# A three-pass graph kernel on one core: the third pass with six chunks read back, weights on ScalarE and two column tiles

## The chip, the core and the metric

The kernel runs on one core of one Trainium2 chip. The metric is the device time in microseconds of one execution, median over three runs. TensorE (PE) multiplies, VectorE (DVE) and ScalarE (ACT) do elementwise work, GpSimd (POOL) issues the gathers, and SyncE (SP) issues most plain transfers.

## The reference, cut to what matters

Two graph layers over 12,500 nodes of 128 channels, each with a residual and a layer norm. The second layer takes the 412,500 edges sorted by destination:

```python
norm = dinv[row_f] * ew_f * dinv[col_f]
xt = x @ conv_w
msg = xt[row_f] * norm[:, None]
out = jax.ops.segment_sum(msg, col_f, num_segments=n)
return out + conv_b
```

`ew` comes from a small MLP on both end nodes of an edge, `deg` is the sum of the `ew_f` at each destination, and `dinv = 1 / sqrt(deg)`.

## The kernel before

Edges are cut into 404 groups of 1024 (`BATCH`), a group into 8 chunks (`UNITS`) of 128. All passes run over the groups with four slots (`SLOTS`), so that a group's buffers come free for the group four later. Destinations of one group lie in a window of 40 nodes (`WIN`), so a segment sum is a product with a one-hot matrix of 128 edges by 40 nodes, added to `acc` at the window's offset (`win_cur`).

The first pass computes the first layer. The second finds the edge weights: GpSimd gathers 8 chunks of table rows per group (`gather`, L620), and ScalarE stores the node rows of the first `KEPT` = 5 chunks to DRAM (`edge_rows`, L1070), since they lie in the second layer's order already. The third pass sums the messages. `KEPT` chunks of a group are read back by SyncE (L546), the other three gathered by GpSimd. Gathered rows come from `table2`, whose rows have been scaled by `dinv` of the source. Rows read back have not, so their `dinv` is looked up: the source index is split into a low part (7 bits) and a tile number. For each group of the third pass:

- SyncE (`load_idx`, `load_lows`): loads the gather indices, the rows read back, and the low parts of the group two later (`AHEAD`).
- VectorE (`low_one_hot`, L1557): a one-hot of the low parts of the group two later, 640 columns of bf16.
- TensorE (`look_up`, L916): five chunks times three bf16 parts of `dinv`, which gives 98 candidates for each edge.
- VectorE (`weigh`, for the next group): makes the one-hot (L1226), selects `dinv` from the candidates (L1569, once per chunk), multiplies it with the edge weight (L1576), scales the whole one-hot of 8 x 40 columns by it (L1579).
- ScalarE (`copy_meta`, L1089 and L1090): copies the weights of the gathered chunks, and weights and tile numbers of the kept ones, once the sums of the group before have been added.
- TensorE (`weighted_sums`, L927): eight float32 products, 128 edges by 40 nodes against 128 channels, in one accumulation; each float32 product is two records in the trace.
- ScalarE (L1101) copies the sums to `sums_sb`, TensorE turns them (`turn_sums`, L935), VectorE adds them to `acc` (`add_sums`, L1587).

Nothing plans this order: each engine runs its own loop in the order in which it is written, and semaphores hold it back. `s_gathered` and `p2.rows_full` say that rows have landed, `p2.onehot` that the scaled one-hot is ready, `p2.used` that the weighted sums of a slot are done, `s_copied`, `s_turned` and `p2.added` follow the sums, and `s_found` and `s_sel` the look-ups.

Of the kernel before, what the change touches and what calls it, by code (L numbers as in the profile page):

```python
# [38 lines left out]
AHEAD = 2  # L39
KEPT = 5  # L40
KEPT_EDGES = P * KEPT
# [22 lines left out]
def graph_kernel(nc, x, src, dst, W1, b1, W2, mlp_w1, mlp_b1, mlp_w2, mlp_b2, conv_w, conv_b, out):  # L64
# [41 lines left out]
    with ctx:  # L106
# [3 lines left out]
        def sem(name):  # L110
            return ctx.enter_context(nc.semaphore(name))
# [117 lines left out]
        o4 = o3 + KEPT * NT  # L229
        sums_sb = scratch[0:WIN, o4:o4 + 2 * C].rearrange("w (b c) -> w b c", b=2)  # L230
        assert o4 + 2 * C <= 5 * BLK

# [165 lines left out]
        s_meta = sem("p2_kept_meta_ready")  # L398
        s_copied = sem("p2_sums_copied")
        s_turned = sem("p2_sums_turned")  # L400
        s_gathered = sems("p2_rows_gathered", SLOTS)
# [31 lines left out]
        def candidates(q, u):  # L433

            return psum[:, 4 + q, u * NT:(u + 1) * NT]

        assert KEPT * NT <= 512

# [229 lines left out]
        def _(pe):  # L668
# [251 lines left out]
            def weighted_sums(c, s):  # L920

                pe.wait_ge(p2.rows_full[s], (c + 1) * 16)
                pe.wait_ge(s_gathered[s], (c + 1) * (16 * (UNITS - KEPT)))
                pe.wait_ge(p2.onehot, c * SLOTS + (s + 1))
                pe.wait_ge(s_copied, c * SLOTS + (s + 1))
                for u in range(UNITS):
                    last = nc.tensor.matmul(psum[0:WIN, s, 0:C], onehot[:, s, u, :], rows2[:, s, u, :],  # L927
                                            start=(u == 0), stop=(u == UNITS - 1))
                last.then_inc(p2.used, 1)

            def turn_sums(c, s):
                pe.wait_ge(s_copied, c * SLOTS + (s + 1 + SLOTS))
                pe.wait_ge(p2.added, c * SLOTS + (s + 3))
                pe.sem_inc(s_gate)
                nc.tensor.transpose(psum[:, 6 + s % 2, 0:WIN], sums_sb[:, s % 2, :], ident[0:WIN, 0:WIN])\  # L935
                    .then_inc(s_turned, 1)

            pe.sem_inc(s_turned, 2)
            for j in range(AHEAD):
                look_up(0, j - AHEAD)  # L940
# [19 lines left out]
        def _(act):  # L960
# [127 lines left out]
            def copy_meta(at, m):  # L1088
                nc.scalar.activation(weight[:, m % SLOTS, KEPT:UNITS], meta[:, 1, bass.ds(at + KEPT, UNITS - KEPT)], ACT.Copy)  # L1089
                nc.scalar.activation(kept_meta[:, m % SLOTS, :, :], meta[:, 1:3, bass.ds(at, KEPT)],  # L1090
                                     ACT.Copy).then_inc(s_meta, 1)

            copy_meta(0, 0)
            with act.Fori(0, end, NB) as c0, act.Fori(0, NB) as b:
                c = c0 + b
                for s in range(SLOTS):
                    act.wait_ge(p2.added, c * SLOTS + (s + 2))
                    copy_meta(b * (SLOTS * UNITS) + (s + 1) * UNITS, s + 1)
                    act.wait_ge(p2.used, c * SLOTS + (s + 1 + SLOTS))
                    act.wait_ge(s_turned, c * SLOTS + (s + 1))  # L1100
                    nc.scalar.activation(sums_sb[:, s % 2, :], psum[0:WIN, s, 0:C], ACT.Copy).then_inc(s_copied, 1)  # L1101

# [5 lines left out]
        def _(dve):  # L1108
# [112 lines left out]
            def window(b, s):  # L1221
                return dve.value_load(win_cur[0:1, bass.ds(b * SLOTS + s, 1)], min_val=0, max_val=NPAD)

            def make_onehot(b, s):
# [321 lines left out]
            wait_table2(dve)  # L1546
            dve.wait_ge(s_s2c, NBLK)
            dve.sem_inc(p2.added, SLOTS)
            dve.sem_inc(s_look, SLOTS)
# [10 lines left out]
            def weigh(c, b, m):  # L1560

                s = m % SLOTS

                make_onehot(b, m).then_inc(p2.chain, 1)
# [8 lines left out]
                w = window(b, m - 1) if m else None  # L1573
# [29 lines left out]
            end_pass(p2, 1)  # L1603


# [50 lines left out]
```

## Time and profile before

| | us |
|---|---|
| median of three runs | 8486.6 |
| the three runs | 8485.9, 8486.6, 8494.12 |
| profiled execution | 8485.29 |
| its span | 8483.5 |
| busy in the span: GpSimd, TensorE, VectorE, ScalarE | 6307.2, 6187.0, 4596.3, 2554.9 |

The span runs from the first to the last instruction of the profiled execution. Busy time overlaps between engines, so it doesn't add up to the span; which engine sets the pace has to be read pass by pass. The granted clock is TensorE's, as a share of 2.4 GHz. [...]

### The profile page before, as it was taken

How to read it: one execution, taken by the hardware profiler on the slowest of the kernel's cores; microseconds unless marked ns; L12 is line 12 of the kernel's file. 1: busy time of each engine (PE TensorE's matmuls, PEld its weight loads, DVE VectorE, ACT ScalarE, POOL GpSimd, SP SyncE). 2: the span in 40 equal slices, each digit the busy share in tenths (PEclk: the TensorE clock that was granted, in tenths of full speed). 3: DMA queues.
4: the chain of work that ended last, by engine and by line, in shares of the span. 5: the costliest groups of instructions: out<-in, count | busy, mean ns of one | idle time of the engine just before them, and what ended most of it. 6: DMA issues, size and time to landing. Idle time of an engine off the chain costs nothing.

```text
span 8483.5 us, 215056 instructions
## 1 busy us (share of the span) xinstructions
PE 6187.0 (73%) x64860; PEld 5347.6 (63%) x64860; DVE 4596.3 (54%) x19938; ACT 2554.9 (30%) x6005; POOL 6307.2 (74%) x6512
## 2 busy tenths in 40 slices
PE   4999998898896666666666666666666667777776
PEld 4888887787886555555555555555555556666665
DVE  7777777777777333333333333333333377777777
ACT  3444444444444222222222222222222211111112
POOL 6777777777774777777777777777777777777775
PEclk7999999999998555555555555555555589999999
DMA  3222222222226444444444444444444466666664
GB/s 114 61 61 61 60 60 60 61 61 60 61 60 146 113 114 113 113 112 113 114 113 113 112 113 114 112 113 113 113 114 112 109 174 178 177 178 178 177 178 137
DMA packets 903948, 942.65 MB, mean 111 GB/s; under 512 B 301996, under 2 KB 744230, under 8 KB 903658
## 3 DMA queue, kind: packets, MB, share of 16 engines
q0 software_dynamic: 261520, 544.21, 23.2%
q1 hardware_dynamic: 353577, 254.51, 10.7%
q10 hardware_dynamic: 288818, 143.56, 6.0%
q8 instruction: 14, 0.23, 0.0%
q14 instruction: 19, 0.16, 0.0%
HBM read 769.12 MB, written 175.69 MB: 111 GB/s over the span
## 4 chain that ended last, share of the span: by engine, by line
POOL 51%; issue 28%; PE 11%; DVE 6%; DMA 2%; DVEq 2%; ACT 1%; POOLq 0%; SPq 0%; ACTq 0%
POOL arena L620 44%; POOL arena L632 6%; PE psum L798 4%; PE psum L748 3%; PE psum L734 2%; DVE arena L1300 1%; DVEq L1312 1%; DMA arena<-in_x_dram,idx 1%; PE psum L758 1%; DVE arena L1299 1%; DVE acc L1322 1%; ACT y_all L1029 0%; ACT arena L994 0%; PE psum L726 0%; DVE acc L1136 0%
## 5 line engine op out<-in xcount | busy, mean ns | idle before, releaser
L620 POOL DMA_INDIRECT arena<-table,idx x4444 | 4264.2, 960 | 1382.2 <-issue 1353.4
L632 POOL DMA_INDIRECT arena<-in_x_dram,idx x1944 | 1884.3, 969 | 620.6 <-issue 593.2
L862 PE MATMUL psum<-ident,arena 128*40 128x128 f32 x3248 | 760.6, 414 | 1177.5 <-DVE arena L1226 1177.5
L1491 DVE TENSOR_TENSOR arena<-psum,arena 128x512 f32<-128x512 f32 x404 | 279.4, 692 | 2246.8 <-DMA arena<-table,idx 2239.7
L994 ACT ACTIVATE arena<-psum 128x294 bf16<-128x294 f32 x2608 | 1087.0, 417 | 1312.9 <-PE psum L734 1177.0
L870 PE MATMUL psum<-arena 40*128 40x64 f32 x6464 | 1399.7, 407 | 0.4
L798 PE MATMUL psum<-arena,y_all 128*128 128x96 bf16 x15876 | 1391.8, 211 | 0.0
L870 PEld LDWEIGHTS psum<-arena 40*128 40x128 f32 x6464 | 1344.8, 316 | 44.5 <-ACT arena L1062 14.2
L862 PEld LDWEIGHTS psum<-ident,arena 128*40 128x40 f32 x3248 | 436.4, 144 | 1378.8 <-issue 1225.6
L798 PE MATMUL psum<-arena 128*128 128x96 bf16 x7938 | 1267.3, 211 | 0.0
L798 PEld LDWEIGHTS psum<-arena,y_all 128*128 128x128 bf16 x15876 | 1162.3, 101 | 38.3
L927 PE MATMUL psum<-arena 128*40 128x128 f32 x6464 | 775.9, 273 | 409.0 <-DMA arena<-table,idx 220.4
L927 PEld LDWEIGHTS psum<-arena 128*40 128x40 f32 x6464 | 680.9, 117 | 445.4 <-issue 443.1
L1067 ACT ACTIVATE arena<-arena 128x512 f32<-128x512 f32 x404 | 254.5, 630 | 2247.6 <-DVE arena L1491 2247.6
L734 PE MATMUL psum<-arena 128*128 128x294 bf16 x2608 | 776.1, 298 | 190.0 <-DVE arena L1300 169.6
L798 PEld LDWEIGHTS psum<-arena 128*128 128x128 bf16 x7938 | 840.2, 106 | 24.2
L1299 DVE TENSOR_SCALAR arena<-arena 128x128 bf16<-128x128 f16 x2608 | 703.6, 270 | 210.5 <-PE psum L734 208.6
L1300 DVE TENSOR_SCALAR arena<-arena 128x294 bf16<-128x294 f16 x2608 | 817.2, 315 | 0.0
L879 PEld LDWEIGHTS psum<-arena 128*1 128x1 f32 x6464 | 411.8, 117 | 444.9 <-DVE arena L1510 418.3
L879 PE MATMUL psum<-arena 128*1 128x40 f32 x6464 | 494.1, 264 | 261.4 <-DVE arena L1510 253.6
L748 PE MATMUL psum<-arena 128*128 128x40 f32 x3888 | 514.2, 282 | 51.6 <-DMA arena<-in_x_dram,idx 34.5
L748 PEld LDWEIGHTS psum<-arena 128*128 128x128 f32 x3888 | 482.5, 194 | 104.9 <-issue 92.8
(223 smaller groups left out, 7343.4 us busy)
## 6 DMA issues: line engine op xcount, KB each, us to landing
edge_rows<-arena ACTq DMA_DIRECT2D x404, 320.0 KB, 2.9
arena<-edge_rows SPq DMA_DIRECT2D x404, 320.0 KB
arena<-table,idx POOLq DMA_INDIRECT x4444
arena<-src_lo SPq DMA_DIRECT2D x406, 160.0 KB
arena<-in_x_dram,idx POOLq DMA_INDIRECT x1944
arena<-x_pad SPq DMA_DIRECT2D x162, 64.0 KB
x_part<-arena ACTq DMA_DIRECT2D x162, 64.0 KB
table<-arena SPq DMA_DIRECT2D x14, 672.0 KB, 4.9
```

The lines of the kernel that those rows point to most:

```text
L620: pool.indirect_dma_start(out=place[:, s, u, :], out_offset=None, in_=table, in_offset=bass.IndirectOffsetOnAxis(idx[:, s, u:u + 1], 0)).t ...
L632: pool.indirect_dma_start(out=rows0[:, k % SLOTS0, u, :], out_offset=None, in_=x, in_offset=bass.IndirectOffsetOnAxis(idx0[:, q:q + 1], 0) ...
L734: nc.tensor.matmul(psum[:, j % RING, 0:HALF * SPAN], lo_at[:, j % RING, :], hot[:, j % RING, :], start=True, stop=True).then_inc(s_built, 1)
L748: last = nc.tensor.matmul(psum[:, 6, g * WIN:(g + 1) * WIN], rows0[:, k % SLOTS0, u, :], onehot0[:, k % SLOTS0, u, :], start=False, stop=( ...
L798: last = nc.tensor.matmul(psum[:, 4, 0:DCH * SPAN], x_parts[i % 3][:, hi * C:(hi + 1) * C], cnt[:, hi, :], start=(ph == 0 and i == 0), sto ...
L862: last = nc.tensor.transpose(oh_psum(at % 2)[:, u * P:(u + 1) * P], onehot[:, at, u, :], ident[:, :])
L870: last = nc.tensor.matmul(psum[:, 4 + s % 2, u * H:(u + 1) * H], oh_t[:, s % 2, u, :], d_win[:, s, :], start=True, stop=True)
L879: last = nc.tensor.matmul(psum[0:1, 6 + s % 2, 0:WIN], ew[:, s, u:u + 1], onehot[:, s, u, :], start=(u == 0), stop=(u == UNITS - 1))
L927: last = nc.tensor.matmul(psum[0:WIN, s, 0:C], onehot[:, s, u, :], rows2[:, s, u, :], start=(u == 0), stop=(u == UNITS - 1))
L994: nc.scalar.activation(cnt[:, half * HALF:(half + 1) * HALF, j * SPAN:(j + 1) * SPAN], psum[:, j % RING, 0:HALF * SPAN].rearrange("p (h d) ...
L1299: nc.vector.tensor_scalar(lo_at[:, j % RING, :], counter[:, 0:P], key_lo[:, j:j + 1], None, ALU.is_equal)
L1300: nc.vector.tensor_scalar(hot[:, j % RING, :], counter[:, half * n:(half + 1) * n], key[:, j:j + 1], None, ALU.is_equal).then_inc(s_hot, 1)
```

## The change

`KEPT` goes from 5 to 6: six chunks of each group are stored in the second pass and read back in the third, and two are gathered. The look-ups get a sixth chunk, and their candidates spread over two PSUM banks for each of two groups.

The scaling of the one-hot moves from VectorE to ScalarE (`scale`): eight activations of 128x40, one per chunk, in place, with the edge's weight as a scale from an SBUF column. VectorE signals the weights with a new semaphore (`s_wt`). ScalarE's loop copies metadata two groups ahead, without the wait for `p2.added`, then copies the sums, then scales the next group's one-hot.

The weighted sums put even chunks into columns 0 to 39 and odd chunks into columns 64 to 103 of the array (`tile_position`), in two accumulations side by side in one PSUM bank; banks 0 and 1 take turns. The copy to `sums_sb` takes all 104 rows, and the turn is now a product with a stacked identity (`stacked`), which also adds the two halves. Rows 40 to 63 are zeroed once before the pass.

VectorE adds the sums of a group one group later; the last of each four is added in its own iteration.

```diff
-KEPT = 5
+KEPT = 6
+TILE = 64
+TILES = 2
...
-            return psum[:, 4 + q, u * NT:(u + 1) * NT]
+            return psum[:, 2 + 2 * q + u // 3, (u % 3) * NT:(u % 3 + 1) * NT]
...
-                pe.wait_ge(s_copied, c * SLOTS + (s + 1))
+                pe.wait_ge(s_copied, c * SLOTS + (s + 3))
                 for u in range(UNITS):
-                    last = nc.tensor.matmul(psum[0:WIN, s, 0:C], onehot[:, s, u, :], rows2[:, s, u, :],
-                                            start=(u == 0), stop=(u == UNITS - 1))
+                    o = u % TILES * TILE
+                    last = nc.tensor.matmul(psum[o:o + WIN, s % 2, 0:C], onehot[:, s, u, :], rows2[:, s, u, :],
+                                            start=(u < TILES), stop=(u >= UNITS - TILES), tile_position=(0, o))
                 last.then_inc(p2.used, 1)
...
-                nc.tensor.transpose(psum[:, 6 + s % 2, 0:WIN], sums_sb[:, s % 2, :], ident[0:WIN, 0:WIN])\
-                    .then_inc(s_turned, 1)
+                nc.tensor.matmul(psum[:, 6 + s % 2, 0:WIN], sums_sb[:, s % 2, :], stacked[0:TALL, :],
+                                 start=True, stop=True).then_inc(s_turned, 1)
...
+            def scale(count, s):
+                act.wait_ge(s_wt, count)
+                for u in range(UNITS):
+                    last = nc.scalar.activation(onehot[:, s, u, :], onehot[:, s, u, :], ACT.Copy, scale=weight[:, s, u:u + 1])
+                last.then_inc(p2.onehot, 1)
+
             copy_meta(0, 0)
+            copy_meta(UNITS, 1)
+            scale(1, 0)
             with act.Fori(0, end, NB) as c0, act.Fori(0, NB) as b:
                 c = c0 + b
                 for s in range(SLOTS):
-                    act.wait_ge(p2.added, c * SLOTS + (s + 2))
-                    copy_meta(b * (SLOTS * UNITS) + (s + 1) * UNITS, s + 1)
+                    copy_meta(b * (SLOTS * UNITS) + (s + AHEAD) * UNITS, s + AHEAD)
                     act.wait_ge(p2.used, c * SLOTS + (s + 1 + SLOTS))
                     act.wait_ge(s_turned, c * SLOTS + (s + 1))
-                    nc.scalar.activation(sums_sb[:, s % 2, :], psum[0:WIN, s, 0:C], ACT.Copy).then_inc(s_copied, 1)
+                    nc.scalar.activation(sums_sb[:, s % 2, :], psum[0:TALL, s % 2, 0:C], ACT.Copy).then_inc(s_copied, 1)
+                    scale(c * SLOTS + (s + 2), (s + 1) % SLOTS)
...
                 nc.vector.tensor_tensor(weight[:, s, 0:KEPT], dinv_src[:, s, :], kept_meta[:, s, 0, :], ALU.mult)\
-                    .then_inc(p2.chain, 1)
-                dve.wait_ge(p2.chain, c * (2 * SLOTS) + (2 * m + 2))
-                nc.vector.tensor_tensor(onehot[:, s, :, :], onehot[:, s, :, :],
-                                        weight[:, s, :].unsqueeze(2).to_broadcast([P, UNITS, WIN]),
-                                        ALU.mult).then_inc(p2.onehot, 1)
+                    .then_inc(s_wt, 1)
...
                         w = weigh(c, b, s + 1)
-                        add_sums(c, w, s)
+                        if s:
+                            add_sums(c, w, s - 1)
+                    add_sums(c, load_offset(b, SLOTS - 1), SLOTS - 1)
```

ScalarE's instructions for one group of the third pass's loop, before: metadata of the next group, then the sums (`p2_slot_used` is `p2.used`).

```order
L1089 ISA [waits p2_sums_added]
L1089 ACTIVATE arena<-meta 128x3
L1090 ISA
L1090 ACTIVATE arena<-meta 128x10
L1099 REGISTER_ALU
L1101 ACTIVATE arena<-psum 40x128 [waits p2_sums_turned,p2_slot_used]
```

The same place in the changed kernel, whose line numbers are its own: `copy_meta` is L1100 and L1101, the copy of the sums L1119, `scale` L1107.

```order
L1100 ISA
L1100 ACTIVATE arena<-meta 128x2
L1101 ISA
L1101 ACTIVATE arena<-meta 128x12
L1117 REGISTER_ALU
L1119 ACTIVATE arena<-psum 104x128 [waits p2_sums_turned,p2_slot_used]
L1105 REGISTER_ALU
L1107 ACTIVATE arena<-arena 128x40 [waits p2_weights_ready]
L1107 ACTIVATE arena<-arena 128x40 x7
```

The wait for the added sums is gone from the metadata copies, and eight scalings stand behind the copy of the sums.

VectorE's instructions for one group of the loop before (third of four), from the one-hot of low parts to the add:

```order
L1557 TENSOR_SCALAR arena<-arena,lane 128x640
L1226 ISA
L1226 TENSOR_TENSOR arena<-meta,iota_cur 128x320
L1569 SCALAR_TENSOR_TENSOR arena<-tile_no,arena,psum 128x98 x5
L1222 ISA
L1222 TENSOR_LOAD win_cur
L1222 ISA x2
L1574 REGISTER_ALU
L1576 TENSOR_TENSOR arena<-arena 128x5
L1578 REGISTER_ALU
L1579 TENSOR_TENSOR arena<-arena 128x320
L1587 ISA
```

The fourth group of the four in the changed kernel (L1581 is the one-hot of low parts, L1592 a selection, L1599 the weight, L1606 the add):

```order
L1581 TENSOR_SCALAR arena<-arena,lane 128x768
L1249 ISA
L1249 TENSOR_TENSOR arena<-meta,iota_cur 128x320
L1592 SCALAR_TENSOR_TENSOR arena<-tile_no,arena,psum 128x98 x6
L1244 ISA
L1244 TENSOR_LOAD win_cur
L1597 REGISTER_ALU
L1599 TENSOR_TENSOR arena<-arena 128x6
L1606 ISA
L1606 TENSOR_TENSOR acc<-acc,psum 128x40
L1244 ISA
L1244 TENSOR_LOAD win_cur
```

The scaling has left VectorE, and a second offset is loaded in the fourth group, with a second add behind it; the first group of the four has none.

## Rows read from the trace of the kernel before

**Rows 1.** The page, 40 slices of the span.

```profile
POOL 6777777777774777777777777777777777777775
PEclk7999999999998555555555555555555589999999
```

**Rows 2.** Source line L1587: min/median/max ns, first and last start in us.

```profile
L1587 DVE TENSOR_TENSOR acc<-acc,psum x404: 195/197/199, 6847.1 to 8411.8; 128x40 f32 x135
```

**Rows 3.** Windows: PE, PEld, DVE, ACT, POOL busy us; clock, DMA share, GB/s.

```profile
3150.00:6780.00 3630.00, 2349.29 (x14504) 1964.83 (x14501) 1198.45 (x3261) 917.34 (x1268) 2743.08 (x2901) 0.52 0.41 113
6847.00:8412.00 1565.00, 1159.81 (x12897) 1013.70 (x12896) 1128.67 (x6047) 205.91 (x1207) 1189.98 (x1202) 1.00 0.61 177
```

**Rows 4.** Groups by line, third pass: busy us, mean ns, then idle us before.

```profile
L620 POOL DMA_INDIRECT arena<-table,idx x1202 | 1190.0, 990 | 366.3 <-issue 366.3
L927 PE MATMUL psum<-arena 128*40 128x128 f32 x6448 | 772.3, 273 | 404.8 <-DMA arena<-table,idx 220.4 <-issue 183.7 <-DVE arena L1579 0.6
...
L916 PE MATMUL psum<-arena 128*128 128x98 bf16 x6045 | 341.0, 207 | 0.0
...
L1090 ACT ACTIVATE arena<-meta 128x10 f32 x402 | 82.5, 205 | 0.0
```

**Rows 5.** Timeline of one group: start us, us, instruction [idle before, releaser].

```profile
7510.78 0.38 DVE L1557 TENSOR_SCALAR arena<-arena,lane 128x640 bf16<-128x640 bf16 x1
7511.08 0.48 DVE L1226 TENSOR_TENSOR arena<-meta,iota_cur 128x320 f32<-128x320 f32 x1
...
7511.44 1.68 PEld L927 LDWEIGHTS psum<-arena 128*40 128x40 f32 x16 [1.03 <-issue]
7511.47 1.91 PE L927 MATMUL psum<-arena 128*40 128x128 f32 x16 [0.94 <-DMA arena<-table,idx]
7511.48 0.31 DVE L1569 SCALAR_TENSOR_TENSOR arena<-tile_no,arena,psum 128x98 f32<-128x98 f32 x1
...
7512.78 0.17 DVE L1576 TENSOR_TENSOR arena<-arena 128x5 f32<-128x5 f32 x1
7512.98 0.49 DVE L1579 TENSOR_TENSOR arena<-arena 128x320 f32<-128x320 f32 x1
...
7513.31 0.85 PE L916 MATMUL psum<-arena 128*128 128x98 bf16 x15
7513.42 0.27 ACT L1101 ACTIVATE arena<-psum 40x128 f32<-40x128 f32 x1 [3.23 <-PE psum L927]
...
7513.59 0.20 ACT L1089 ACTIVATE arena<-meta 128x3 f32 x1
7513.70 0.21 ACT L1090 ACTIVATE arena<-meta 128x10 f32 x1
...
7514.09 0.25 PE L935 MATMUL psum<-ident,arena 40*128 40x40 f32 x1
...
7514.48 0.20 DVE L1587 TENSOR_TENSOR acc<-acc,psum 128x40 f32 x1 [1.01 <-PE psum L935]
...
7515.26 1.91 PE L927 MATMUL psum<-arena 128*40 128x128 f32 x16 [0.92 <-issue]
```

**Rows 6.** Groups by line, second pass, GpSimd.

```profile
L620 POOL DMA_INDIRECT arena<-table,idx x2901 | 2743.3, 946 | 883.7 <-issue 883.7
```

**Rows 7.** DMA queues in the third pass: packets, MB, share of 16 engines.

```profile
q1 hardware_dynamic: 172656, 197.30, 43.3%
q0 software_dynamic: 38496, 78.92, 18.0%
```

**Rows 8.** ScalarE with pointers: source lines (min/median/max ns), timeline of L1029.

```profile
L1074 ACT ACTIVATE arena<-arena,w_all x404: 300/301/303, 2756.2 to 6786.1; 128x8 f32<-128x8 f32 x135
...
L1029 ACT ACTIVATE y_all<-arena x196: 477/478/495, 2639.3 to 8479.5; 128x128 f32<-128x128 f32 x196
...
8424.28 2.80 ACT L1029 ACTIVATE y_all<-arena 128x128 f32<-128x128 f32 x7 [13.31 <-DVE arena L1437]
```

**Rows 9.** Groups by line, 6700 to 8483 us: kept indices before the pass.

```profile
L1538 DVE TENSOR_SCALAR meta<-meta 128x2020 int32<-128x2020 int32 x1 | 1.2, 1235 | 0.0
```

More of the change, by code:

```diff
@@ L229, in graph_kernel @@
         o4 = o3 + KEPT * NT
-        sums_sb = scratch[0:WIN, o4:o4 + 2 * C].rearrange("w (b c) -> w b c", b=2)
-        assert o4 + 2 * C <= 5 * BLK
+        TALL = (TILES - 1) * TILE + WIN
+        sums_sb = scratch[0:TALL, o4:o4 + 2 * C].rearrange("w (b c) -> w b c", b=2)
+        o5 = o4 + 2 * C
+        stacked = scratch[:, o5:o5 + WIN]
+        assert o5 + WIN <= 5 * BLK
         taken0 = [0]
@@ L399, in graph_kernel @@
         s_copied = sem("p2_sums_copied")
+        s_wt = sem("p2_weights_ready")
+        s_stack = sem("p2_stacked_identity")
         s_turned = sem("p2_sums_turned")
@@ L433, in candidates @@
         def candidates(q, u):
-            return psum[:, 4 + q, u * NT:(u + 1) * NT]
-        assert KEPT * NT <= 512
+            return psum[:, 2 + 2 * q + u // 3, (u % 3) * NT:(u % 3 + 1) * NT]
+        assert 3 * NT <= 512 and KEPT <= 6
         def degrees(sp, p, row, n):
@@ L934, in turn_sums @@
                 pe.sem_inc(s_gate)
-                nc.tensor.transpose(psum[:, 6 + s % 2, 0:WIN], sums_sb[:, s % 2, :], ident[0:WIN, 0:WIN])\
-                    .then_inc(s_turned, 1)
+                nc.tensor.matmul(psum[:, 6 + s % 2, 0:WIN], sums_sb[:, s % 2, :], stacked[0:TALL, :],
+                                 start=True, stop=True).then_inc(s_turned, 1)
             pe.sem_inc(s_turned, 2)
+            pe.wait_ge(s_stack, 1)
+            for q in range(2):
+                nc.tensor.matmul(psum[:, q, 0:C], zeros[:, :], zeros[:, :], start=True, stop=True)
             for j in range(AHEAD):
@@ L1222, in window, with load_offset @@
                 return dve.value_load(win_cur[0:1, bass.ds(b * SLOTS + s, 1)], min_val=0, max_val=NPAD)
+            def load_offset(b, s):
+                return nc.values_load(win_cur[0:1, bass.ds(b * SLOTS + s, 1)], engines=[mybir.EngineType.DVE], min_val=0,
+                                      max_val=NPAD, skip_runtime_bounds_check_because="windows are kept within 0 and NPAD")
             def make_onehot(b, s):
@@ L1547, in _ @@
             dve.wait_ge(s_s2c, NBLK)
+            nc.vector.tensor_tensor(stacked, ident[:, 0:WIN], ident[:, TILE:TILE + WIN], ALU.add).then_inc(s_stack, 1)
             dve.sem_inc(p2.added, SLOTS)
@@ L1562, in weigh @@
                 s = m % SLOTS
-                make_onehot(b, m).then_inc(p2.chain, 1)
+                make_onehot(b, m)
                 dve.wait_ge(s_meta, c * SLOTS + (m + 1))
@@ L1572, in weigh @@
                 last.then_inc(s_sel, 1)
-                w = window(b, m - 1) if m else None
+                w = load_offset(b, m - 2) if m >= 2 else None
                 dve.wait_ge(s_sel, c * SLOTS + (m + 3))
                 nc.vector.tensor_tensor(weight[:, s, 0:KEPT], dinv_src[:, s, :], kept_meta[:, s, 0, :], ALU.mult)\
-                    .then_inc(p2.chain, 1)
-                dve.wait_ge(p2.chain, c * (2 * SLOTS) + (2 * m + 2))
-                nc.vector.tensor_tensor(onehot[:, s, :, :], onehot[:, s, :, :],
-                                        weight[:, s, :].unsqueeze(2).to_broadcast([P, UNITS, WIN]),
-                                        ALU.mult).then_inc(p2.onehot, 1)
+                    .then_inc(s_wt, 1)
                 return w
@@ L1600, in _ @@
                         w = weigh(c, b, s + 1)
-                        add_sums(c, w, s)
+                        if s:
+                            add_sums(c, w, s - 1)
+                    add_sums(c, load_offset(b, SLOTS - 1), SLOTS - 1)
                 next_round()
             end_pass(p2, 1)
+            dve.wait_ge(p2.onehot, end * SLOTS + 1)
             n2 = [0]
```

## The prediction

> **What bounds the kernel now.** I first read the 40 slices of the page [rows 1]. GpSimd is busy all along, and TensorE stands near its full clock in the last fifth. That fifth is the third pass, the only place that the change rebuilds. Its length: the add into `acc` (L1587) runs 404 times, from 6847.1 to 8411.8 us [rows 2], so a group takes (8411.8 - 6847.1) / 403 = 3.88 us and the pass some 1568 us. The windows [rows 3] set both passes side by side: in the third, the granted clock is 1.00 (2.4 GHz), TensorE is busy 1159.8 of 1565 us (0.74), ScalarE 206 us, the DMA engines 0.61.
>
> The groups by line [rows 4] name the bound. GpSimd: (1190.0 busy + 366.3 "issue") / 1202 gathers = 1.295 us a gather, and three are 3.88 us, the whole period. It waits for nothing else, so the third pass is bound by GpSimd issuing gathers. The timeline of one group [rows 5] shows the rest in step: VectorE has 1.0 us of idle time before its add, TensorE 0.9 us before the weighted sums, ScalarE over 3 us. The second pass is bound by the same engine: 2743.3 + 883.7 us over 2901 gathers fill 3627 of its 3630 us [rows 6].
>
> **The change part by part.** *Six chunks read back.* One gather of three goes, on 404 groups: GpSimd needs 2 x 1.295 = 2.59 us a group, so up to 404 x 1.29 = 521 us comes free. The question is what ends later than 2.59 us.
>
> *The queues.* SyncE's queue took 0.433 and GpSimd's 0.180 of the DMA engines' time [rows 7], 1.68 and 0.70 us a group. Rows read back and low indices both grow by 6/5, gathers shrink to 2/3: 2.02 + 0.47 = 2.5 us. This stays under the period found below, and the four slots give each load some three groups to land. In the second pass the store grows from 320 to 384 KB; GpSimd sets the pace there and waits for nothing else, so I take 0; ten microseconds would be a delay of 0.025 us on each of 404 groups.
>
> *VectorE.* In [rows 5] the step from the `lo_hot` compare to the one-hot is 0.30 us, from there to the first selection 0.40, five selections to the weight 5 x 0.24 + 0.10, weight to scaling 0.20, scaling 0.49. The scaling goes, one selection of 0.24 comes, the compare grows by a fifth: 0.34 + 0.40 + 1.54 + 0.20 + 0.20 for the add = 2.7 us. Not the bound either.
>
> *TensorE.* The weighted sums are 16 records of 0.273 us [rows 4] that end 1.91 us after the first starts, so one starts every (1.91 - 0.27) / 15 = 0.109 us [rows 5]. Look-ups grow from 15 to 18 records: (0.85 - 0.21) / 14 = 0.046 us apart [rows 4, 5], and three more make 0.14 us; the turn, which starts 0.78 us after them now, will start 0.92 after, and stays one product of 0.25. No row shows two column tiles at work. The bounds for the 16 records are 1.91 us (the tiles take turns) and, if records of different tiles run side by side, half the spacing: 0.27 + 15 x 0.055 = 1.09. The look-up row is the nearest sign of how fast pairs of weight load and product can be issued: 0.046 us apart, faster than the 0.055 needed. I take 1.09 us. Drains between the two ways of using the array would add to it; nothing here prices them, and they lie in the range.
>
> The Trainium skill speaks on both sides. "TensorE: Matmul & The Clock Gate", Part 3, gives 2.38x for three column tiles; by that, 16 records in two tiles would come near 1.09 us. The same part says that a weight load overlaps running products only where the row group differs, and column tiles share theirs; the trace contradicts it, since L927's loads and products already overlap within one row group [rows 5].
>
> *ScalarE.* Eight activations of 128x40 with a weight pointer are added per group. Nearest rows: 0.205 us for 10 elements and 0.27 for 128, without a pointer [rows 4, 5]; 0.301 us for 8 elements with one pointer (L1074); and seven activations with two pointers (L1029) in 2.80 us at 0.478 each, so that each starts 0.09 us before the last ends [rows 8]. One activation: 0.301 + 32 x 0.0006 = 0.32 us; eight: 7 x (0.32 - 0.09) + 0.32 = 1.93 us. Bounds: below, 8 x 0.13 + 0.1 = 1.1 (starts 0.11 us apart as between the two metadata copies, plus 0.02 for elements); above, without overlap, 8 x 0.32 = 2.56. I take 1.93, nearest to the rows with pointers. ScalarE's work is then 0.3 + 0.27 + 1.93 = 2.5 us.
>
> By the page "ScalarE: Activation LUTs" of the Trainium skill (section "What ACT_TABLE_LOAD costs": 186 ns plus 0.833 per element, 93 per pointer, 93 of overlap) the eight would be 7 x 0.219 + 0.312 = 1.85 us, and the total some 30 us less than mine.
>
> *The new ring.* No engine alone needs more than 2.7 us (TensorE: 1.09 to the look-ups, 0.92 to the turn, 0.25), but the order on ScalarE closes a ring. Within one iteration it copies the sums of group s, which waits for `p2.used`, and only behind that scales group s+1, for which the weighted sums of s+1 wait (`p2.onehot`). So a period is all of these in series: weighted sums 1.09, signal to ScalarE 0.04 to 0.11 (0.04 in the group shown; 0.06), from the copy's start to that of the next activation 0.17, scaling 1.93, signal back and first weight load 0.10 (estimate: that wake-up once more plus the 0.03 from load to product). Sum: 1.09 + 0.06 + 0.17 + 1.93 + 0.10 = **3.35 us**. Metadata copies (0.3 us) hide beside the weighted sums, look-ups and turn beside the scaling.
>
> *The added late sums.* VectorE no longer waits for the turn of the present group, except at each fourth: there it adds group 3 at once, before the next selections. Count from the end of weighted sums 3: the turn starts at +0.85 and ends at +1.10, add starts +1.24, compare +1.4, one-hot +1.7, selections +2.1, weight +3.7, ready at +3.9. ScalarE asks for it one period and 0.23 us later, at +3.58. So 0.3 us every fourth group: 0.08 a group, **3.43 us**.
>
> *Setup.* Two instructions over the kept indices take 1.2 us each for 2020 columns [rows 9] and get 2424: 0.25 us more each. Two zero products and the stacked identity are small beside that; together +1 us.
>
> Sum: 404 x (3.88 - 3.43) = 182 us less, 1 more: 8485.3 - 181 = 8304 for an execution like the profiled one, which stands 1.3 us under the median: **8305 us**.
>
> **The rivals.** *The tiles take turns* (other side). Then the ring is 1.91 + 2.26 = 4.17 us, over the 3.88 of now: + 0.29 x 404 = 117, **8605 us**. The ring turns against the change as soon as weighted sums take over 3.88 - 2.26 = 1.62 us. For it: no row shows two products side by side, both tiles write one PSUM bank and stream float32. Against it: the narrow spacing of the look-ups, the overlap of loads and products.
>
> *Partly side by side*, with weighted sums of 1.3 to 1.6 us (drains, loads in the way): 3.56 to 3.86 us a group plus up to 0.05, **8355 to 8480 us**.
>
> *The clock falls.* TensorE's busy share goes from 0.74 to (1.09 + 0.92 + 0.25) / 3.43 = 0.66, and the second pass, with 2349 of 3630 us busy (0.65), stands at 0.52 of the clock [rows 3]. At 1.2 GHz the spacings double: 2.0 + 1.85 + 0.5 = 4.35 us of TensorE work with nothing left to idle, a ring of 2.0 + 2.26 = 4.26. Period 4.35: **8675 us**. Against it: the same share means half the work at the second pass' clock, the gaps here stay near 1.2 us where they are 0.9 now, and the fall would fill TensorE up again.
>
> *Scaling dearer or cheaper.* 2.56 us gives a ring of 3.98 us (**8525 us**); 1.1 us would leave the ring at 2.5, with VectorE's selections and the fourth group as the bound near 3.0 (8130 us). Both ends are far: the rows with pointers leave some 0.1 us around 1.93, 40 us in all.
>
> **How the numbers follow.** Full overlap of the tiles, clock kept: 0.70, 8220 to 8380 us. Partly side by side: 0.10. Turns: 0.10. Clock: 0.07. Dearer scaling: 0.03. Predicted is the first, 8305. It holds 0.80 together with the second, so the range is 8220 to 8480. A change under 0.2% (17 us) can't be told from none: 0.03 of the partial case lies there. Faster 0.77, same 0.03, slower 0.20.
>
> **What would show it.** Right: ScalarE's copy waits for the weighted sums (1.1 us from first start to last end), eight scalings 0.23 us apart follow, TensorE waits for the last of them with "ACT" as releaser, GpSimd idles 0.8 us a group, the period is 3.4 us with a longer one every fourth. Wrong: weighted sums of 1.9 us (turns), a granted clock under 1 in the last slices, GpSimd still gap-free (then the ring isn't the bound), or TensorE waiting for the read-back rows or gathers.

## The result and the profile after

| | us |
|---|---|
| median of three runs, before and after | 8486.6, 8423.1 |
| the three runs after | 8417.6 to 8429.26 |
| ratio of after to before | 0.9923, 95% interval 0.99 to 0.9945 |
| span of the profiled execution, before and after | 8483.5, 8415.8 |

The change gains 64 us of the 182 that were forecast. The direction and the range were right, the size was not.

The 40 slices after, to be held against [rows 1]:

```profile
POOL 6777777777775777777777777777777755555554
PEclk7999999999998555555555555555555579898898
```

GpSimd's busy share falls to a half in the last fifth, as forecast. The clock row is new: in the slices of the third pass it goes between 8 and 9 where it was 9 throughout. The source line of the add (kernel after: min/median/max ns, first and last start) and the window over the third pass (columns as in [rows 3]):

```profile
L1606 DVE TENSOR_TENSOR acc<-acc,psum x404: 195/197/200, 6857.4 to 8345.1; 128x40 f32 x135
```

```profile
6853.00:8345.00 1492.00, 1021.58 (x14541) 889.62 (x14536) 1050.01 (x6451) 905.10 (x4439) 777.32 (x803) 0.89 0.67 194
```

The pass is 1487.7 us from first to last add, against 1564.7 [rows 2]: 77 us less, 3.69 us a group. It starts 10 us later. The second pass has its old pace (10.00 us a group in both profiles), and the delay is there when the last gather of the first pass starts, at 2594.2 us before and 2603.7 after. That pass has the same code. In the profiles below this gather starts at 2593.9 us in the kernel with five chunks, and between 2597.9 and 2605.4 in all that have six. So the delay goes with the sixth chunk and isn't shown to be scatter; how `KEPT` could act there was not tried.

Groups by line from 6830 to 8360 us, to be held against [rows 4]:

```profile
L627 POOL DMA_INDIRECT arena<-table,idx x808 | 791.2, 979 | 716.6 <-DMA idx<-meta 572.9 <-issue 143.7
L1107 ACT ACTIVATE arena<-arena 128x40 f32<-128x40 f32 x3240 | 748.7, 316 | 93.5 <-DVE arena L1599 87.5 <-issue 6.1
...
L935 PE MATMUL psum<-arena 128*40 128x128 f32 x6464 | 489.6, 299 | 472.9 <-ACT arena L1107 472.9
L923 PE MATMUL psum<-arena 128*128 128x98 bf16 x7308 | 457.1, 223 | 0.0
...
L943 PE MATMUL psum<-arena 104*128 104x40 f32 x808 | 174.9, 305 | 0.0
```

Eight scalings at 0.316 us, weighted sums that wait 473 us in all for L1107, the scaling; GpSimd waits 573 us for its indices, which are loaded once a slot is free. The timeline of one group at the full clock shows the ring (columns as in [rows 5]):

```profile
7520.29 1.07 PE L935 MATMUL psum<-arena 128*40 128x128 f32 x16 [1.18 <-ACT arena L1107]
...
7521.30 0.98 PE L923 MATMUL psum<-arena 128*128 128x98 bf16 x18
7521.40 0.28 ACT L1119 ACTIVATE arena<-psum 104x128 f32<-104x128 f32 x1 [1.17 <-PE psum L935]
...
7521.58 1.85 ACT L1107 ACTIVATE arena<-arena 128x40 f32<-128x40 f32 x8
...
7522.12 0.38 PE L943 MATMUL psum<-arena 104*128 104x40 f32 x2
...
7523.32 0.19 ACT L1100 ACTIVATE arena<-meta 128x2 f32 x1
...
7523.67 1.07 PE L935 MATMUL psum<-arena 128*40 128x128 f32 x16 [1.18 <-ACT arena L1107]
```

Weighted sums of 1.07 us, 0.04 us to the copy, 0.18 to the first scaling, 1.85 for the eight, 0.24 to the next weighted sums: 3.38 us. All 16 records take 1.07 us where they took 1.91 [rows 5], so the two column tiles do run side by side. No drain shows between tiled and untiled products: the look-ups start 0.06 us before the last record ends, as they did before (0.07).

The fourth group of four. VectorE adds its sums at once (the second L1606 in a row), and so the weights of the group two later come late. The weighted sums in the listing are those of the fourth group, of the next one, which is on time, and of the one that waits:

```profile
7523.67 1.07 PE L935 MATMUL psum<-arena 128*40 128x128 f32 x16 [1.18 <-ACT arena L1107]
...
7525.50 0.38 PE L943 MATMUL psum<-arena 104*128 104x40 f32 x2
...
7526.02 0.20 DVE L1606 TENSOR_TENSOR acc<-acc,psum 128x40 f32 x1 [1.70 <-PE psum L943]
...
7526.43 0.42 DVE L1581 TENSOR_SCALAR arena<-arena,lane 128x768 bf16<-128x768 bf16 x1 [0.22 <-issue]
...
7526.94 1.07 PE L935 MATMUL psum<-arena 128*40 128x128 f32 x16 [1.06 <-ACT arena L1107]
...
7528.71 0.17 DVE L1599 TENSOR_TENSOR arena<-arena 128x6 f32<-128x6 f32 x1
...
7528.91 1.86 ACT L1107 ACTIVATE arena<-arena 128x40 f32<-128x40 f32 x8 [0.50 <-issue]
...
7530.90 1.07 PE L935 MATMUL psum<-arena 128*40 128x128 f32 x16 [1.76 <-ACT arena L1107]
```

From the end of the fourth group's weighted sums (7524.74) to the wake-up of the scaling are 4.17 us; I had 3.9. The turn is two records now and ends 0.04 us later than I had it, and the compare starts 0.41 us behind the add instead of 0.16. ScalarE was ready at 7528.3, so 0.6 us are lost, not 0.3, and TensorE idles 1.76 us before the next weighted sums.

TensorE alone, 14 us later, from the group before such a wait on:

```profile
7540.96 1.07 PE L935 MATMUL psum<-arena 128*40 128x128 f32 x16 [1.06 <-ACT arena L1107]
...
7544.92 1.07 PE L935 MATMUL psum<-arena 128*40 128x128 f32 x16 [1.76 <-ACT arena L1107]
7545.93 1.55 PE L923 MATMUL psum<-arena 128*128 128x98 bf16 x18
7547.28 0.61 PE L943 MATMUL psum<-arena 104*128 104x40 f32 x2
7548.31 1.94 PE L935 MATMUL psum<-arena 128*40 128x128 f32 x16 [0.41 <-ACT arena L1107]
7550.17 1.65 PE L923 MATMUL psum<-arena 128*128 128x98 bf16 x18
...
7552.55 1.94 PE L935 MATMUL psum<-arena 128*40 128x128 f32 x16 [0.31 <-ACT arena L1107]
...
7556.67 1.07 PE L935 MATMUL psum<-arena 128*40 128x128 f32 x16 [0.21 <-ACT arena L1107]
```

Behind the idle 1.76 us that end at 7544.92 the weighted sums still take 1.07 us. Then the look-ups take 1.55 us (0.98 above), the next weighted sums 1.94 and the turn 0.61, 1.6 to 1.8 times their time at the full clock: the clock has fallen to its lower level (1.2 GHz). The next groups are 4.24 us apart, and TensorE has 0.3 us of idle time left. Then the clock is back, and the cycle starts again: it falls anew at 7576.8 us. A window clock of 0.89 means 0.11 x 2 x 1492 = 328 us at the half clock.

### The profile page after: what moved, and what is told of

The parts are those of the page before. It is cut to its first block, busy times and chain, and to the rows that moved or that the text cites. A ratio compares the mean times of both kernels' runs of the same rounds, so it can differ in the third digit from the quotient of the medians.

```text
span 8415.8 us, 220341 instructions
## 1 busy us (share of the span) xinstructions
PE 6049.0 (72%) x66486; PEld 5226.7 (62%) x66486; DVE 4514.3 (54%) x20344; ACT 3255.6 (39%) x9247; POOL 5895.8 (70%) x6108
## 4 chain that ended last, share of the span: by engine, by line
POOL 48%; issue 25%; PE 11%; DVE 7%; ACT 6%; DMA 1%; DVEq 1%; POOLq 0%; ACTq 0%; SPq 0%
POOL arena L627 35%; POOL arena L639 12%; ACT arena L1107 5%; PE psum L935 4%; DVE arena L1592 2%; PE psum L805 2%; PE psum L755 2%; PE psum L923 1%; DMA arena<-in_x_dram,idx 1%; PE psum L741 1%; DVE arena L1249 1%; DVE arena L1323 1%; DVEq L1335 0%; ACT y_all L1040 0%; DVE acc L1155 0%
## 5 line engine op out<-in xcount | busy, mean ns | idle before, releaser
L627 POOL DMA_INDIRECT arena<-table,idx x4040 | 3849.1, 953 | 1717.4 <-issue 1127.9
L935 PE MATMUL psum<-arena 128*40 128x128 f32 x6464 | 489.6, 299 | 472.9 <-ACT arena L1107 472.9
L1107 ACT ACTIVATE arena<-arena 128x40 f32<-128x40 f32 x3240 | 748.7, 316 | 93.5 <-DVE arena L1599 87.5
L1592 DVE SCALAR_TENSOR_TENSOR arena<-tile_no,arena,psum 128x98 f32<-128x98 f32 x2430 | 608.1, 314 | 201.8 <-PE psum L923 195.6
L935 PEld LDWEIGHTS psum<-arena 128*40 128x40 f32 x6464 | 379.5, 127 | 516.3 <-issue 516.3
```

The lines of the kernel that those rows point to most:

```text
L627: pool.indirect_dma_start(out=place[:, s, u, :], out_offset=None, in_=table, in_offset=bass.IndirectOffsetOnAxis(idx[:, s, u:u + 1], 0)).t ...
L935: last = nc.tensor.matmul(psum[o:o + WIN, s % 2, 0:C], onehot[:, s, u, :], rows2[:, s, u, :], start=(u < TILES), stop=(u >= UNITS - TILES) ...
L1107: last = nc.scalar.activation(onehot[:, s, u, :], onehot[:, s, u, :], ACT.Copy, scale=weight[:, s, u:u + 1])
L1592: last = nc.vector.scalar_tensor_tensor(picked[:, u, :], tile_no[:, :], kept_meta[:, s, 1, u:u + 1], candidates(m % 2, u), ALU.is_equal, A ...
```

## The experiments

Pass lengths here run from the first to the last add of the third pass. 403 groups divide them, and 404 in the three kernels with all sums late, which add 405 times. The ratio is to the kernel before as it ran beside each on the same chip; its median there was 8485.7 to 8487.6 us. "Half the scalings" leaves four of eight chunks unscaled, so its result is wrong; it serves for timing alone.

| kernel | median us | ratio to before (95%) | pass us | us a group | clock in the pass |
|---|---|---|---|---|---|
| before | 8486.6 | | 1564.7 | 3.88 | 1.00 |
| the change | 8423.1 | 0.9923 (0.99 to 0.9945) | 1487.7 | 3.69 | 0.89 |
| all sums late | 8278.8 | 0.9754 (0.9738 to 0.977) | 1353.2 | 3.35 | 1.00 |
| filler products | 8338.1 | 0.9824 (0.9807 to 0.984) | 1409.2 | 3.50 | 1.00 |
| one tile | 8618.2 | 1.0156 (1.0139 to 1.0173) | 1687.4 | 4.19 | 1.00 |
| scaling on VectorE | 8201.8 | 0.9663 (0.9647 to 0.968) | 1271.5 | 3.16 | 1.00 |
| half the scalings | 8115.2 | 0.9563 (0.9547 to 0.9579) | 1196.9 | 2.97 | 0.95 |
| scaling on VectorE, one tile | 8247.4 | 0.972 (0.9703 to 0.9736) | 1321.4 | 3.28 | 1.00 |
| scaling on VectorE, all sums late | 8149.9 | 0.9603 (0.9587 to 0.9619) | 1228.1 | 3.04 | 1.00 |
| scaling first, all sums late | 8300.5 | 0.9778 (0.9761 to 0.9794) | 1376.4 | 3.41 | 0.96 |
| five chunks | 8457.3 | 0.9966 (0.9954 to 0.9979) | 1535.7 | 3.81 | 0.87 |
| six chunks alone | 8268.9 | 0.9741 (0.9725 to 0.9758) | 1348.3 | 3.35 | 1.00 |

### All sums one group late

```diff
-                        if s:
-                            add_sums(c, w, s - 1)
-                    add_sums(c, load_offset(b, SLOTS - 1), SLOTS - 1)
+                        add_sums(c, w, s - 1)
...
+            add_sums(end, wl, -1)
```

The offsets come from `win_late`, the list of windows shifted by one, whose first entry points past the nodes; PSUM bank 7 is zeroed for the first add.

> The changed kernel, but the sums of every group are added one group later, the fourth of four too (its offset comes from a list shifted by one). In the changed kernel a full-clock group takes 3.385 us, the first of each four 3.961, and the mean over the pass is 3.70 us because the granted clock is at half for 22% of it. Theory 1, the wait at each fourth group makes the gap in TensorE's work after which its clock falls: both go, 404 x 3.385 = 1368 us for the pass, some 126 us less than the changed kernel, about 8297 us, clock 1.00 in the pass. Theory 2, the clock falls because TensorE has too little work on the whole: the clock stays near 0.89, only the wait goes, 46 us less, about 8377 us. Theory 3, the wait is not the fourth group's but a transfer's: no change, 8423 us.

Measured: 8278.8 us. The adds and the pass' window:

```profile
L1613 DVE TENSOR_TENSOR acc<-acc,psum x405: 195/197/200, 6854.4 to 8207.6; 128x40 f32 x135
```

```profile
6854.00:8207.00 1353.00, 893.18 (x14542) 775.08 (x14536) 1071.11 (x6456) 893.29 (x4438) 788.13 (x805) 1.00 0.74 214
```

Theory 1 has forecast the time and the clock. The clock is 1.00 over the pass, although TensorE is busy for less of it than before: 893 of 1353 us (0.66), before 0.74. Taken alone, the run still leaves theory 2 a way out. Where the clock was full, TensorE was busy for 0.62 of the time in the change (all such time from 6870 to 8000 us), so the late sums also gave it more work per unit of time. The comparison behind the next run closes it. The ring is left alone: 3.35 us a group, as forecast.

### Filler products behind the turn

```diff
                     turn_sums(c, s)
+                    for _ in range(8):
+                        nc.tensor.matmul(psum[:, (s + 1) % 2, 256:384], zero16[:, 0:P], zero16[:, 0:128], start=True, stop=True)
```

> The changed kernel with eight products of zeros (128x128 bf16, about 0.4 us) behind each turn of the sums, into unused columns of a PSUM bank: TensorE's idle time before the next weighted sums is 1.18 us, so they fit. Theory 1 and 2, 80 us of the pass are lost to the half clock, and the clock follows TensorE's work: clock 1.00, about 8343 us, the first of each four groups still 3.96 us. Rival, the slow groups are slow for another reason than the clock (the index transfers for which GpSimd waits): no gain, 8423 us or more.

Measured: 8338.1 us. The adds and the window:

```profile
L1608 DVE TENSOR_TENSOR acc<-acc,psum x404: 195/197/201, 6856.3 to 8265.5; 128x40 f32 x135
```

```profile
6856.00:8265.00 1409.00, 1067.07 (x17715) 927.05 (x17709) 1046.03 (x6436) 902.73 (x4426) 767.08 (x800) 1.00 0.71 205
```

The clock stays up, the first of each four groups still takes 3.96 us (median by position), the others 3.39, 3.38 and 3.26. So the falls of the clock cost 1487.7 - 1409.2 = 78 us. The wait at the fourth group costs 1409.2 - 1353.2 = 56 us, and 59 once the one interval more of the late sums (3.35 us) is taken off.

What TensorE did before a fall can be read in all kernels, from 6870 to 8000 us. In the change the clock falls 29 times, each time 0.2 to 1.5 us behind an idle stretch of 1.75 to 1.93 us. Its 23 stretches of over 2 us (up to 2.67) all come right behind the clock's return: they follow from a fall and don't cause it. Not every wait brings a fall, since there are 76 stretches of over 1.7 us.

Longest idle stretch and falls in the others: before 1.58 us (once) and 0; all sums late 1.21 and 0; filler 1.49 and 0; scaling on VectorE 1.49 and 0; six chunks alone 0.79 and 0; half the scalings 1.91 and 32; scaling first 1.90 and 27; five chunks 3.02 and 35. The longest stretch alone doesn't decide: scaling on VectorE has 88 stretches between 1.4 and 1.49 us and no fall, while the falls of scaling first come behind stretches of 1.21 to 1.64 us (median 1.46), and its stretches of 1.9 us behind the falls. The mean busy share doesn't decide either. Where the clock is full, it is 0.62 in the change, 0.66 with all sums late, 0.74 before and 0.76 with half the scalings, whose clock falls all the same. One of that kernel's stretches at the full clock, 64.22 of 84 us busy, with a fall at 7424.3 us, 0.3 us behind an idle stretch of 1.62 us:

```profile
7339.00:7423.00 84.00, 64.22 (x1049) 55.64 (x1046) 75.08 (x465) 40.70 (x202) 57.78 (x59) 1.00 0.86 252
```

So removing or filling the wait removes the falls in this kernel; what decides between a wait that brings one and a wait that doesn't stays open.

### One column tile

```diff
-TILES = 2
+TILES = 1
...
-            nc.vector.tensor_tensor(stacked, ident[:, 0:WIN], ident[:, TILE:TILE + WIN], ALU.add).then_inc(s_stack, 1)
+            nc.vector.tensor_copy(stacked, ident[:, 0:WIN]).then_inc(s_stack, 1)
```

> The changed kernel with all eight products in one column tile: weighted sums of 1.91 instead of 1.07 us. Ring theory (copy of the sums and eight scalings stand behind the weighted sums, the next weighted sums behind them): 3.385 + 0.84 = 4.22 us a group, no extra wait at the fourth, clock 1.00; 404 x 4.22 = 1706 us for the pass, about 8635 us. Rival, the weighted sums stand beside the work that sets the period: at most 50 us more than 8423.

Measured: 8618.2 us, 4.19 us a group. The ring is longer by just what the weighted sums are longer (1.91 - 1.07 = 0.84; 4.19 - 3.35 = 0.84). They stand in the ring, and this was the forecast of the rival in which the tiles take turns: 4.17.

A stretch of its timeline:

```profile
7503.25 1.91 PE L935 MATMUL psum<-arena 128*40 128x128 f32 x16 [1.05 <-ACT arena L1107]
...
7505.19 0.27 ACT L1119 ACTIVATE arena<-psum 40x128 f32<-40x128 f32 x1 [2.00 <-PE psum L935]
...
7505.37 1.85 ACT L1107 ACTIVATE arena<-arena 128x40 f32<-128x40 f32 x8
...
7507.35 1.83 PE L935 MATMUL psum<-arena 128*40 128x128 f32 x15 [0.94 <-ACT arena L1107]
```

### The scaling back on VectorE

```diff
-                    .then_inc(s_wt, 1)
+                    .then_inc(p2.chain, 1)
+                dve.wait_ge(p2.chain, c * (2 * SLOTS) + (2 * m + 2))
+                nc.vector.tensor_tensor(onehot[:, s, :, :], onehot[:, s, :, :],
+                                        weight[:, s, :].unsqueeze(2).to_broadcast([P, UNITS, WIN]),
+                                        ALU.mult).then_inc(p2.onehot, 1)
...
-                    scale(c * SLOTS + (s + 2), (s + 1) % SLOTS)
```

> The changed kernel with the scaling of the one-hot back on VectorE, as one instruction of 128x320; six chunks, two tiles and the late sums stay. Ring theory: without the scalings behind the copy the ring is open, and VectorE's own work is the bound, 2.7 + 0.49 = 3.2 us a group: 404 x 3.25 = 1313 us, about 8245 us, faster than the changed kernel by 180 us. Rival, VectorE's load was what had to shrink and the move to ScalarE is what brings the gain: 0.49 us a group more, 8500 us or above.

Measured: 8201.8 us, 221 us under the change.

A stretch of its timeline:

```profile
7500.33 1.07 PE L935 MATMUL psum<-arena 128*40 128x128 f32 x16 [0.80 <-DVE arena L1600]
...
7501.52 0.28 ACT L1118 ACTIVATE arena<-psum 104x128 f32<-104x128 f32 x1 [2.52 <-PE psum L935]
...
7502.57 0.54 DVE L1600 TENSOR_TENSOR arena<-arena 128x320 f32<-128x320 f32 x1
...
7503.04 0.18 DVE L1608 TENSOR_TENSOR acc<-acc,psum 128x40 f32 x1
...
7503.37 1.07 PE L935 MATMUL psum<-arena 128*40 128x128 f32 x16 [0.83 <-DVE arena L1600]
```

Its window:

```profile
6853.00:8124.00 1271.00, 891.93 (x14472) 768.22 (x14470) 1200.26 (x6835) 201.64 (x1206) 782.11 (x801) 1.00 0.79 227
```

The copy of the sums and the scaling no longer stand in one line: the scaling (L1600) starts 1.2 us after the end of the weighted sums of the group before, when VectorE comes to it, and no wait of it names their copy. Weighted sums are 3.04 us apart, with VectorE gap-free between. The window over the pass has VectorE busy 1200 of 1271 us; it is the bound, save for the wait at the fourth group (3.70 us against 3.00, 2.99 and 2.87, medians by position). The move to ScalarE, the part of the change that was to relieve VectorE, costs more than it gives.

### Half the scalings

```diff
-                for u in range(UNITS):
+                for u in range(0, UNITS, 2):
```

> The changed kernel with only the four even chunks of each group scaled by ScalarE; the odd ones are left unscaled, so this part of the computation is missing. Ring theory: four scalings less are 4 x 0.22 = 0.88 us less in the ring, 3.385 becomes 2.5, and the next bound decides: VectorE's 2.75 us and the wait at the fourth group, 2.9 to 3.1 us a group, 8110 to 8190 us. Rival, the scalings stand beside the period: 8423 us as before.

Measured: 8115.2 us; the groups take 3.90, 2.52, 2.61 and 2.46 us (medians by position). Four scalings less bring the three undisturbed groups from 3.38 to 2.5, as the ring demands. The wait at the fourth group takes a part back, and the clock falls again.

### Scaling on VectorE with one tile

The diffs of "One column tile" and "The scaling back on VectorE" together.

> Scaling on VectorE, six chunks, sums late as in the change, but one column tile: against the run with two tiles (8202 us) it shows what the tiles are worth once the ring is open, and against the run with six chunks alone (8269 us) what the late sums are worth. Theory (the weighted sums of 1.91 us now stand beside VectorE's 3.0 us; TensorE's own work is 1.91 + 0.92 + 0.35 = 3.2 us): 3.2 to 3.3 us a group, 8215 to 8260 us. Rival, the tiles were what made the sixth chunk pay: 8350 us or more.

Measured: 8247.4 us. Out of the ring the tiles are worth 8247.4 - 8201.8 = 46 us; in it they were worth 8618.2 - 8423.1 = 195 us. That is net: the kernel with one tile has neither the falls of the clock nor the longer first group of four (78 and 59 us), and 195 + 78 + 59 = 332 us is near the 0.84 x 403 = 339 by which its ring is longer.

### Scaling on VectorE, all sums late

> Both edits together: scaling on VectorE and the sums of every group one group late. With the scaling on VectorE alone the groups take 3.70, 3.02, 3.01 and 2.92 us (mean 3.16), with the wait at the fourth gone in the changed kernel the first of four came level with the others. Theory (open ring, VectorE's own work the bound): 2.98 us a group, 404 x 0.18 = 73 us less than 8202, about 8130 us. Rival, the wait only moves to another engine (TensorE or the transfers, with the DMA engines 0.75 busy by then): under 20 us less.

Measured: 8149.9 us, 52 us under the run without the second edit, some 20 less than expected: the first of four groups fell from 3.70 to 3.06 us (medians), but another rose by 0.1 (means by position 3.10, 3.14, 3.02 and 2.90, where the run without the second edit had 3.70, 3.02, 3.00 and 2.92). It is the fastest kernel here that leaves nothing out, 336 us under the kernel before. In its window VectorE is busy 1198 of 1228 us:

```profile
6848.00:8076.00 1228.00, 890.34 (x14520) 772.61 (x14517) 1197.77 (x6857) 201.87 (x1207) 793.06 (x804) 1.00 0.80 236
```

### Scaling before the copy of the sums, all sums late

The diff is against the kernel with all sums late.

```diff
+                    scale(c * SLOTS + (s + 2), (s + 1) % SLOTS)
                     act.wait_ge(p2.used, c * SLOTS + (s + 1 + SLOTS))
                     act.wait_ge(s_turned, c * SLOTS + (s + 1))
                     nc.scalar.activation(sums_sb[:, s % 2, :], psum[0:TALL, s % 2, 0:C], ACT.Copy).then_inc(s_copied, 1)
-                    scale(c * SLOTS + (s + 2), (s + 1) % SLOTS)
```

> Scaling stays on ScalarE, but stands before the copy of the sums instead of behind it, and all sums are added late. Ring theory: the eight scalings then run beside the weighted sums of the group before, the ring of 3.35 us opens, and what is left is VectorE's 2.75 us, ScalarE's 2.4 us and the way from look-up over selection, weight and scaling to the weighted sums over two groups (about 6.0 us, 3.0 us a group): 2.9 to 3.1 us, 1172 to 1252 us for the pass, 8100 to 8180 us. Rival, ScalarE is the bound by its amount of work, wherever the scalings stand: near 8279, as with the late sums alone.

Measured: 8300.5 us, no better than with the late sums alone (8278.8). My expectation was wrong. The clock fell here too, 27 times from 6870 to 8000 us. TensorE, ScalarE and the weights in the timeline:

```profile
7502.48 1.07 PE L937 MATMUL psum<-arena 128*40 128x128 f32 x16
...
7503.52 0.23 DVE L1606 TENSOR_TENSOR arena<-arena 128x6 f32<-128x6 f32 x1
...
7503.78 1.86 ACT L1110 ACTIVATE arena<-arena 128x40 f32<-128x40 f32 x8 [1.57 <-DVE arena L1606]
...
7505.55 0.26 ACT L1123 ACTIVATE arena<-psum 104x128 f32<-104x128 f32 x1
...
7505.95 0.39 PE L945 MATMUL psum<-arena 104*128 104x40 f32 x2 [1.49 <-ACT arena L1123]
...
7506.75 1.07 PE L937 MATMUL psum<-arena 128*40 128x128 f32 x16 [0.41 <-issue]
...
7509.22 0.49 PEld L937 LDWEIGHTS psum<-arena 128*40 128x40 f32 x10
```

Now the copy stands behind the scaling. The scaling waits for the weights (1.57 us), the copy follows at 7505.55, the turn waits 1.49 us for the copy, and the next weighted sums stand behind the turn on TensorE. Two weighted sums come soon after each other, then there is a gap of over 4 us: look-up, six selections, scaling, copy, turn and weighted sums make one ring over two groups, of about 6.8 us. I had left out copy and turn. ScalarE's amount of work wasn't the bound either: it is busy 898 of 1377 us.

### Five chunks

```diff
-KEPT = 6
+KEPT = 5
```

> The changed kernel with five chunks read back and three gathered. GpSimd needs 3 x 1.295 = 3.88 us a group again, over the ring's 3.35: the pass takes 1569 us, as before, about 8490 us; the first of four groups no longer stands out. Rival, the transfers were the bound of the changed kernel (fewer bytes are read back here): under 8423 us.

Measured: 8457.3 us, 33 us under the expectation. GpSimd is gap-free again: (1161.7 + 366.7) / 1203 = 1.270 us a gather, against 1.295 before, which is 3.81 us a group. Why a gather costs 0.025 us less was not tried. The expectation failed in one more point: the first of four groups still stands out (medians 3.91, 3.48, 3.52 and 3.44 us), and the clock falls 35 times; neither costs much while GpSimd sets the pace. Without the sixth chunk the rest of the change is worth 28 us.

Groups by line of the pass:

```profile
L627 POOL DMA_INDIRECT arena<-table,idx x1203 | 1161.7, 966 | 366.7 <-issue 362.1 <-DMA idx<-meta 4.6
```

### Six chunks and nothing else

```diff
-KEPT = 5
+KEPT = 6
...
-            return psum[:, 4 + q, u * NT:(u + 1) * NT]
+            return psum[:, 2 + 2 * q + u // 3, (u % 3) * NT:(u % 3 + 1) * NT]
...
-                pe.wait_ge(s_copied, c * SLOTS + (s + 1))
+                pe.wait_ge(s_copied, c * SLOTS + (s + 3))
...
-                    last = nc.tensor.matmul(psum[0:WIN, s, 0:C], onehot[:, s, u, :], rows2[:, s, u, :],
+                    last = nc.tensor.matmul(psum[0:WIN, s % 2, 0:C], onehot[:, s, u, :], rows2[:, s, u, :],
```

> The kernel before with six chunks read back and nothing else (candidates in two PSUM banks a group, sums in two banks): scaling on VectorE, one column tile, sums added in their own iteration. TensorE's 1.91 + 0.92 + 0.25 us and VectorE's 3.2 us a group stand beside each other, and the way from weighted sums over turn and add to the one-hot two groups later is about 6.4 us: 3.2 to 3.4 us a group, 8230 to 8310 us, faster than the changed kernel. Rival (the other parts of the change are needed for the sixth chunk to pay): within 60 us of 8487.

Measured: 8268.9 us, 218 us under the kernel before and 154 under the change.

The adds and the window:

```profile
L1587 DVE TENSOR_TENSOR acc<-acc,psum x404: 183/197/199, 6847.2 to 8195.5; 128x40 f32 x135
```

```profile
6847.00:8195.00 1348.00, 1216.51 (x14105) 1066.11 (x14104) 1223.49 (x6851) 205.59 (x1207) 787.80 (x800) 1.00 0.72 214
```

TensorE (1217 us busy of 1348) and VectorE (1223) are both nine tenths busy, so no wait of over a tenth of the pass is left on either. Neither is gap-free, and what holds the last tenth was not tried; my expectation had a way of 3.2 us a group over two groups. The late sums, with the metadata further ahead and the new turn, then bring 21 us (8247.4), the two tiles 46 more (8201.8), and the last wait 52 (8149.9), each as long as the scaling stays on VectorE.

## Why the prediction was wrong in size

**Bound of the kernel before, GpSimd:** right. With five chunks the pass is GpSimd's again, with six GpSimd waits for indices.

**Sizes of the new work:** right within some hundredths of a microsecond. Weighted sums in two tiles 1.09 forecast, 1.07 measured; eight scalings 1.93 and 1.85. The signal back to TensorE was too small, 0.10 us against 0.24, and the dearer scaling made up for more than half of it; that the sum comes out within 0.03 us is partly luck. "ScalarE: Activation LUTs" of the Trainium skill gave 1.85, an estimate from its figures (section "What ACT_TABLE_LOAD costs"); by its rule the trace agrees, with 0.316 us for one against its 0.312, and one every (1.85 - 0.316) / 7 = 0.219 us. The sentence of the Trainium skill's "TensorE: Matmul & The Clock Gate", Part 3, that loads overlap products only across row groups doesn't hold here: 16 loads of 0.127 us on average, 2.0 us in all, and 16 products of one row group fit into 1.07 us. The 1.09 us that the prediction took from the 2.38x of the Trainium skill's same part doesn't follow from it: 2.38x for three tiles is 0.79 a tile, which for two gives 1.91 / 1.59 = 1.20 us, an estimate; the 1.09 stands on the halved spacing alone.

**The ring:** right, and shown three times: 3.35 us forecast, 3.35 measured with the fourth group's wait gone (3.38 in the single group above); one tile adds 0.84, half the scalings take 0.9.

**The late sums:** mechanism right, size off. "So 0.3 us every fourth group: 0.08 a group" measured 0.6 us, and 59 / 403 = 0.15 a group. That is 27 us. The start of a loop iteration behind the second add and the turn's second record were not in the count.

**The clock:** the step that failed. The forecast's sum had nothing for it, and the rival had it fall for good, at 4.35 us a group (measured 4.24 at the lower level), against which it said that "the fall would fill TensorE up again". That it would fall, fill TensorE up, rise and fall again was not thought of. It did this 29 times in 1130 us, stood at the lower level for 328 us of the pass, and cost 78 us. The argument from the mean busy share was wrong too: with all sums late it is the 0.66 that was forecast, and the clock stays up; with half the scalings it is 0.76 at the full clock, and the clock falls. In the changed kernel the runs tie the falls to the idle stretch of 1.76 us before the weighted sums in each four groups, the same wait that was undersized above: without it, or with products put into it, there are none. "The gaps here stay near 1.2 us" held for three groups of four.

Summed up: forecast 1564.7 - 182 = 1383 us for the pass; plus 27 for the fourth group, plus 78 for the clock, gives 1488, measured 1487.7. Two things come on top of these 27 + 78 = 105 us: the 10 us by which the profiled execution was late into the pass, for which the forecast had nothing either, and the 5 us by which it stands under the median.

**The range:** held by luck. The main case, full overlap with the clock kept, had 8220 to 8380 us, and its overlap came true while its time did not. 8423.1 lies in the part given to tiles partly side by side (weighted sums of 1.3 to 1.6 us), which did not happen. That part's upper end was also reckoned short: 3.86 + 0.05 us a group gives about 8497, not 8480. A sign that the prediction itself had named as one of being wrong, a granted clock under 1 in the last slices, came.

**What was not asked:** what each part of the change is worth. Six chunks alone give 218 us; the change as a whole gives 64, since its scaling on ScalarE closes a ring that the kernel before did not have. The forecast saw the ring and priced it, and compared it with the old kernel only, not with the change less that part.

## What to carry to other kernels

Moving work from a busy engine to an idle one can cost more than it saves: ask what stands ahead of it in the new engine's queue, and whether that waits for the consumer of the moved work. Add up such a ring before any engine's load. Where one group of several has an extra wait, look at TensorE's idle stretch there by itself: here one of 1.76 us in some 14 us of regular work cost 78 us through the clock, on top of the 59 us of the wait, and eight products of zeros took back the clock's part.

## What the runs showed of the hardware

- Two column tiles ran float32 products side by side: 16 records in 1.07 us instead of 1.91, in the changed kernel and in the same kernel with one tile.
- A kernel with TensorE busy for 0.66 of the pass kept the full clock of 2.4 GHz, while one that was busy for 0.76 of its time at the full clock lost it 32 times. In the changed kernel each of 29 falls came 0.2 to 1.5 us behind an idle stretch of 1.75 to 1.93 us; eight products of zeros behind each turn, which left 1.49 us as the longest stretch, kept the clock up.
